# A feed-forward stage: its output bias added by GpSimd, and the norm weights and first two query weight blocks split before the stage

## The chip, the cores and the metric

The kernel runs on one core of a Trainium2 chip. Its metric is the device time of one execution in microseconds. TensorE multiplies, VectorE and ScalarE work on the products and the operands, GpSimd takes some element-wise work, SyncE starts the transfers.

## What is computed

Two layers of a model with 16 sequences of 32 tokens of width 512 (512 token rows), each with a cross-attention to a context of 512 rows per sequence, an attention, and a feed-forward part. The change touches the joint between the attention of layer 0, its feed-forward part and the cross-attention of layer 1. Cut to that:

```
x = x + attn0(layernorm(x))                      # ends in ctx @ Wo, 32 heads
n = layernorm(x)
routing = softmax(n @ gate_w.T)                  # 8 experts
in_scale, out_scale = routing @ in_channel_scale, routing @ out_channel_scale
x = x + ((n * in_scale) @ sign(weight).T * out_scale + bias)
n = layernorm(x)
q = rmsnorm(n @ Wq.T, q_norm_w)                  # 32 heads of 128
k = rmsnorm(ctx_4096 @ Wk.T, k_norm_w)           # 8 heads of 128
```

## The kernel before, in words

The kernel is written with one instruction stream per engine, in the order in which the engine runs it; semaphores tie them together (`wait_ge` on one side, `then_inc` on the other). Nothing reorders the streams. The token rows lie in four tiles of 128 rows (`TT` = 4, index t), held in `x`; the normalised rows are `xn`, and their transposes are kept as a pair of half-precision tensors, `xTh` (high) and `xTl` (low), so that three matmuls (`split3`, lines 592 to 594) give a product of single precision.

**A norm.** `update_and_norm(ve, update, p, r)` is the VectorE side of a residual update and the norm behind it, for the four tiles: `update(t)`, `norm_stats` (lines 1080, 1082, 1084: statistics), one tile later `norm_out` (line 1088), one more later `split_low_tile` (line 1104). Between them GpSimd takes the root (`ln_root`, line 2043), TensorE transposes (line 576), ScalarE makes the high half (`split_high`, line 1655).

**The end of attention 0.** TensorE runs `tiles_then_transposes`: the product of the last four heads for tiles 0, 1 and 2, then the transpose of tile 0, the product for tile 3, and the transposes of tiles 1, 2 and 3. VectorE's `l0_update(t)` (line 1290) adds the product to `x`. Ahead of it stand two fills (lines 1291 and 1292). ScalarE first makes the feed-forward's weights: the sign (line 1787, which waits for `f_loaded`, 11 small and large loads), three scalings of the channel scales (line 1790), the gate's high half (line 1791).

**The feed-forward stage.** VectorE makes the low halves of the gate (line 1296) and of the scales (line 1300), then the softmax over the experts (lines 1302 to 1319), copies the transposed routing (line 1321), scales `xn` (line 1325), adds the bias to tiles 0 and 1 of `x` (line 1327), makes the four low halves (`split_low(ve, 3)`), adds the bias to tiles 2 and 3 (line 1330). `ffn_update(t)` multiplies TensorE's product (lines 761 and 762) by the output scale, line 1335, and adds it to `x`, line 1338, in `update_and_norm(ve, ffn_update, 3, 4)`.

**The query projection.** `wqk` is the product of the two norm weights and a constant (lines 1342 and 1344). The 32 weight blocks `wqr` go through `NQ` = 4 buffers. `query_weight(n)` on ScalarE makes the high half of a block (line 1808), `query_weight(n)` on VectorE the low half (line 1349), TensorE's `qstep(n)` multiplies, ScalarE's `query_high` and VectorE's `query_low` (line 1354) take the product. TensorE waits for `q_low` of its block. The first two blocks are loaded right behind the feed-forward's weights.

```
            query_weight(0)
            query_weight(1)
            for n in range(NH):
                ...
                if n + 2 < NH:
                    query_weight(n + 2)
                ...
                query_low(n)
```

Of the kernel before, what the change touches and what calls it, by code (L numbers as in the profile page):

```python
# [8 lines left out]
ALU = mybir.AluOpType  # L9
ACT = mybir.ActivationFunctionType  # L10
# [9 lines left out]
TT = N // P  # L20
# [11 lines left out]
NH, NKV, HD = 32, 8, 128  # L32
# [5 lines left out]
WS = 64.0  # L38
QS = 16.0
# [21 lines left out]
def build(nc, A, out):  # L61
    ctx = ExitStack()
    with ctx:
        def sb(name, shape, dt=F32):
            return ctx.enter_context(nc.sbuf_tensor(name, shape, dt))

        def sem(name):
            return ctx.enter_context(nc.semaphore(name))
# [3 lines left out]
        x = sb("x", [P, TT, D])  # L72
# [26 lines left out]
        nrm = sb("nrm", [P, 2])  # L99
        wqk = sb("wqk", [P, 1])  # L100
# [4 lines left out]
        def view(size, dt=F32):  # L105
            words = size if dt in (F32, I32) else size // 4 if dt == U8 else size // 2
            v = area[:, taken[0]:taken[0] + words]
            taken[0] += words
            return v if dt == F32 else v.bitcast(dt)
# [17 lines left out]
        s = {n: sem(n) for n in names}  # L127
# [4 lines left out]
        wq_loaded = [sem(f"wq_loaded{i}") for i in range(4)]  # L132
# [46 lines left out]
        fbias = view(D)  # L179
# [72 lines left out]
        NQ = 4  # L252
# [7 lines left out]
        wqr = [view(KC * HD).rearrange("p (c n) -> p c n", c=KC) for _ in range(NQ)]  # L260
        wqh = [view(KC * HD, F16).rearrange("p (c n) -> p c n", c=KC) for _ in range(NQ)]
        wql = [view(KC * HD, F16).rearrange("p (c n) -> p c n", c=KC) for _ in range(NQ)]
# [64 lines left out]
        def bview(i, a, b):  # L327
            return bank[i][:, 0:a * b].rearrange("p (a b) -> p a b", a=a)
# [19 lines left out]
        def norm_at(p, t):  # L348
            return TT * 4 + NORMS.index((p, t)) + 1 if p >= 4 else TT * p + t + 1
# [727 lines left out]
        def norm_stats(ve, p, t):  # L1077
            n = norm_at(p, t)
            ve.wait_ge(s["x_ready"], n - TT) if p else ve.wait_ge(x_loaded[t], 16)
            ve.bn_stats(stats[:, t, :], x[:, t, :]).then_inc(s["ln_stats"], 1)  # L1080
            ve.wait_ge(s["ln_stats"], n)
            ve.bn_aggr(mv[:, t, :], stats[:, t, :]).then_inc(s["ln_aggr"], 1)
            ve.wait_ge(s["ln_aggr"], n)
            ve.tensor_scalar(vare[:, t:t + 1], mv[:, t, 1:2], EPS, 1.0, ALU.add, ALU.mult).then_inc(s["ln_var"], 1)  # L1084

        def norm_out(ve, p, t):
            ve.wait_ge(s["ln_rstd"], norm_at(p, t))
            ve.tensor_scalar(xn[:, t, :], x[:, t, :], mv[:, t, 0:1], rstd[:, t:t + 1], ALU.subtract, ALU.mult).then_inc(s["ln_out"], 1)  # L1088

        def update_and_norm(ve, update, p, r):  # L1090

            for t in range(TT + 2):
                if t < TT:
                    update(t)
                    norm_stats(ve, p, t)
                if 1 <= t <= TT:
                    norm_out(ve, p, t - 1)
                if t >= 2:
                    split_low_tile(ve, r, t - 2)

        def split_low_tile(ve, r, t):
            ve.wait_ge(s["xt_high"], TT * r + t + 1)
            tok = slice(t * P, (t + 1) * P)
            ve.tensor_tensor(xTl[:, :, tok], bview(t % 2, KC, P), xTh[:, :, tok], ALU.subtract).then_inc(s["xt_low"], 1)

        def split_low(ve, r):
            for t in range(TT):
                split_low_tile(ve, r, t)

        @block.vector  # L1110
        def _(ve):
# [178 lines left out]
                ve.scalar_tensor_tensor(out=x[:, t, :], in0=bank[ACC[t]][:], scalar=1.0 / (WS * PS), in1=x[:, t, :], op0=ALU.mult, op1=ALU.add).then_inc(s["x_ready"], 1)  # L1290
            ve.memset(fs16[0:KR], 0.0).then_inc(s["f_fill"], 1)
            ve.memset(rt3, 0.0).then_inc(s["f_fill"], 1)
            update_and_norm(ve, l0_update, 2, 2)

            ve.wait_ge(s["w_high"], NKV * NU + 1)
# [27 lines left out]
            for t in range(TT):  # L1323
                ve.wait_ge(s["f_inscale"], t + 1)
                ve.scalar_tensor_tensor(out=xn[:, t, :], in0=bank[4 + t][:], scalar=1.0 / (RS * FSC), in1=xn[:, t, :], op0=ALU.mult, op1=ALU.mult).then_inc(s["f_y"], 1)
            for t in range(2):
                ve.tensor_tensor(x[:, t, :], x[:, t, :], fbias, ALU.add).then_inc(s["f_bias"], 1)
            split_low(ve, 3)
            for t in range(2, TT):
                ve.tensor_tensor(x[:, t, :], x[:, t, :], fbias, ALU.add).then_inc(s["f_bias"], 1)  # L1330

            def ffn_update(t):
                ve.wait_ge(s["f_os"], t + 1)
# [3 lines left out]
                ve.wait_ge(s["f_bias"], t + 1)  # L1337
                ve.tensor_tensor(x[:, t, :], x[:, t, :], fos[t % 2], ALU.add).then_inc(s["x_ready"], 1)
            update_and_norm(ve, ffn_update, 3, 4)

            ve.wait_ge(s["f_loaded"], 176)
            ve.tensor_tensor(wqk[:], nrm[:, 0:1], nrm[:, 1:2], ALU.mult).then_inc(s["wqk_step"], 1)
            ve.wait_ge(s["wqk_step"], 1)
            ve.tensor_scalar(wqk[:], wqk[:], HD ** -0.5 * QS / WS, 0.0, ALU.mult, ALU.add).then_inc(s["wqk_step"], 1)
            ve.wait_ge(s["wqk_step"], 2)

            def query_weight(n):
                ve.wait_ge(s["q_high"], n + 1)
                ve.scalar_tensor_tensor(out=wql[n % NQ], in0=wqr[n % NQ], scalar=WS, in1=wqh[n % NQ], op0=ALU.mult, op1=ALU.subtract).then_inc(s["q_low"], 1)  # L1349

            def query_low(n):
                h = qhead(n)
# [3 lines left out]
            def query_norm(k):  # L1356
# [4 lines left out]
                ve.wait_ge(s["q_full"], k + 1)  # L1361
                ve.tensor_reduce(rqs[:, k * B:(k + 1) * B], qd, AX_X, ALU.add).then_inc(s["q_ln"], 1)

            query_weight(0)
            query_weight(1)
            for n in range(NH):
                if n == 12:
                    ve.wait_ge(s["f_loaded"], 240 + 64)
# [283 lines left out]
        def split_high(act, r):  # L1652
            for t in range(TT):
                act.wait_ge(s["transposed"], TT * r + t + 1)
                nc.scalar.activation(xTh[:, :, t * P:(t + 1) * P], bview(t % 2, KC, P), ACT.Copy).then_inc(s["xt_high"], 1)

        @block.scalar
        def _(act):
# [130 lines left out]
            for r in range(0, KR, 32):  # L1789
                nc.scalar.activation(fs16[r:r + E], fscale[r:r + E], ACT.Copy, scale=FSC).then_inc(s["f_sign"], 1)  # L1790
            nc.scalar.activation(fgh, fgw, ACT.Copy, scale=WS).then_inc(s["w_high"], 1)
            split_high(act, 2)
            act.wait_ge(s["s_sub"], NKV + 1)
            nc.scalar.activation(rt, rt, ACT.Exp).then_inc(s["s_exp"], 1)
# [6 lines left out]

            split_high(act, 4)

            def query_weight(n):
                act.wait_ge(wq_loaded[n % NQ], 16 * (n // NQ) + 16)
                if n >= NQ:
                    act.wait_ge(s["q_unit"], n - NQ + 1)
                nc.scalar.activation(wqh[n % NQ], wqr[n % NQ], ACT.Copy, scale=WS).then_inc(s["q_high"], 1)

            def query_high(n):  # L1810
                k, slot = n // G, n // G % 2 * G + n % G
                act.wait_ge(s["q_unit"], n + 1)
                if n >= 2:
                    act.wait_ge(s["q_sql"], n - 1)
                if k >= 2:
                    act.wait_ge(s["q_ss"], k - 1)
                nc.scalar.activation(sqh[slot], bank[n % NQ][:], ACT.Square, scale=1.0 / WS).then_inc(s["q_sqh"], 1)
                nc.scalar.activation(sqf[n % 2], bank[n % NQ][:], ACT.Square, scale=1.0 / WS).then_inc(s["q_sq"], 1)
                nc.scalar.activation(Qh[:, qhead(n)].rearrange("p b s -> p (b s)"), bank[n % NQ][:], ACT.Copy, scale=wqk[:, 0:1]).then_inc(s["qh_done"], 1)

            query_weight(0)
            query_weight(1)
            act.wait_ge(s["wqk_step"], 2)
            for n in range(NQ):
                query_weight(n + 2)
                query_high(n)
# [213 lines left out]
        def ln_root(pool, p, tiles=range(TT)):  # L2040
            for t in tiles:
                pool.wait_ge(s["ln_var"], norm_at(p, t))
                pool.tensor_tensor(rstd[:, t:t + 1], vare[:, t:t + 1], neghalf[:, t:t + 1], ALU.pow).then_inc(s["ln_rstd"], 1)  # L2043

        @block.gpsimd
        def _(pool):
# [28 lines left out]
            def group(g, last):  # L2075
                for u in range(NU):
                    if u + LEAD - 1 < NU:
                        w_low(u + LEAD - 1, g)
                    elif not last:
                        w_low(u + LEAD - 1 - NU, g + 1)  # L2080
                    if u >= 1:
                        rope_sum(u - 1, g)
# [2 lines left out]
                group(g, False)  # L2085
            group(NKV - 1, True)
            ln_root(pool, 2)
            ln_root(pool, 3)

            def query_squares(n):  # L2090
# [175 lines left out]
```

## Time and profile before

| | us |
|---|---|
| median of 3 runs | 1589.55 (1587.58 to 1590.46) |
| the profiled execution's own time | 1586.91 |
| its span in the profile | 1585.1 |
| TensorE busy | 1496.3 (94%) |
| VectorE busy | 1063.8 (67%) |
| ScalarE busy | 904.2 (57%) |
| GpSimd busy | 475.1 (30%) |
| mean granted clock of TensorE | 0.976 |

The span is the time from the first to the last instruction of one execution that the hardware profiler recorded; all starts are counted from its beginning. In the rows the engines are PE (TensorE), PEld (its weight loads), DVE (VectorE), ACT (ScalarE), POOL (GpSimd). A matmul's end is modelled: it overlaps the next one's start. "idle before" is how long the engine had stood idle ahead of an instruction, and "<-" names what ended that. The granted clock is 1.00 at 2.4 GHz and 0.50 at 1.2 GHz.

### The profile page before, as it was taken

To read this page: it belongs to the slowest core of one execution; us is meant where nothing else is said; L and a number is where in the kernel's file an instruction comes from. 1 tells how busy PE (TensorE), PEld (TensorE's weight loads), DVE (VectorE), ACT (ScalarE), POOL (GpSimd) and SP (SyncE) were. 2 spreads that over 40 slices of the span, in tenths; PEclk is the share of its full clock that TensorE was granted. 3 is DMA by queue.
4 is the path that set the end of the run, shared out by engine and by line. 5 is a ranking of instruction groups with operands and counts; after the bars stand their busy time and mean duration, and the time that the engine had idled before them with its cause. 6 is when DMAs were issued, how large, how long until landed. Compare 5 with 4: busy or idle time off the path is not lost. (4 is left out here: it accounts for less than half of the span.)

```text
span 1585.1 us, 28443 instructions
## 1 busy us (share of the span) xinstructions
PE 1496.3 (94%) x11348; PEld 758.7 (48%) x11348; DVE 1063.8 (67%) x1945; ACT 904.2 (57%) x1646; POOL 475.1 (30%) x360
## 2 busy tenths in 40 slices
PE   3599998987999999999999999999999999999799
PEld 1256665443444445454545454444444444455444
DVE  6688997666756766776777677766766666655522
ACT  5567774334876665657475657565656665443312
POOL 1188881001543332322232223222322322011000
PEclk9899998998999999999999999999999999999899
DMA  9644543842323333433343334334332345501032
GB/s 338 230 137 147 149 146 120 290 132 74 100 87 94 94 74 94 100 94 74 91 104 83 75 85 108 86 76 92 96 93 73 74 94 132 187 2 42 21 100 86
DMA packets 210652, 173.22 MB, mean 109 GB/s; under 512 B 145543, under 2 KB 154152, under 8 KB 208344
## 3 DMA queue, kind: packets, MB, share of 16 engines
q1 hardware_dynamic: 209224, 171.32, 39.0%
q8 instruction: 89, 1.46, 0.4%
q14 instruction: 43, 0.35, 0.1%
q10 hardware_dynamic: 1296, 0.09, 0.1%
HBM read 128.08 MB, written 9.73 MB: 87 GB/s over the span
## 5 line engine op out<-in xcount | busy, mean ns | idle before, releaser
L593 PE MATMUL bank<-area 128*128 128x512 f16 (+2 forms) x1664 | 483.1, 317 | 0.0
L592 PE MATMUL bank<-area 128*128 128x512 f16 (+2 forms) x1664 | 480.7, 318 | 1.5 <-DVE area L1209 0.8
L594 PE MATMUL bank<-area 128*128 128x512 f16 (+2 forms) x1664 | 481.5, 317 | 0.0
L2117 POOL TENSOR_TENSOR area<-area 128x512 f16<-128x512 f32 x128 | 148.9, 1163 | 297.0 <-ACT area L1859 297.0
L592 PEld LDWEIGHTS bank<-area 128*128 128x128 f16 (+1 forms) x1664 | 154.2, 97 | 145.9 <-issue 15.3
L594 PEld LDWEIGHTS bank<-area 128*128 128x128 f16 (+1 forms) x1664 | 154.3, 97 | 120.8
L593 PEld LDWEIGHTS bank<-area 128*128 128x128 f16 (+1 forms) x1664 | 154.4, 98 | 113.5
L1866 ACT ACTIVATE area<-bank 128x512 f16<-128x512 f32 x128 | 76.6, 598 | 220.9 <-PE bank L594 218.7
L1398 DVE SCALAR_TENSOR_TENSOR area<-bank,area 128x512 f16<-128x512 f32 x128 | 88.5, 691 | 153.0 <-ACT area L1860 153.0
L1401 DVE SCALAR_TENSOR_TENSOR area<-bank,area 128x512 f16<-128x512 f32 x128 | 88.1, 688 | 92.3 <-ACT area L1866 92.3
L1858 ACT ACTIVATE area<-bank 128x512 f16<-128x512 f32 x128 | 79.9, 624 | 91.6 <-PE bank L594 91.6
L2121 POOL TENSOR_TENSOR area<-area 128x512 f16<-128x512 f32 x33 | 39.2, 1187 | 282.5 <-ACT area L1899 282.5
L592 PE MATMUL bank<-xTh,area 128*128 128x512 f16 x288 | 111.5, 387 | 5.8 <-DVE area L1349 2.5
L593 PE MATMUL bank<-xTl,area 128*128 128x512 f16 x288 | 111.1, 386 | 0.0
L594 PE MATMUL bank<-xTh,area 128*128 128x512 f16 x288 | 110.9, 385 | 0.0
L2043 POOL TENSOR_TENSOR rstd<-vare,neghalf 128x1 f32<-128x1 f32 x24 | 19.1, 798 | 277.2 <-DVE vare L1084 277.2
L592 PE MATMUL bank<-area,Qh 128*128 128x512 f16 x256 | 98.8, 386 | 3.3 <-DVE Ql L1217 3.3
L1417 DVE SCALAR_TENSOR_TENSOR area<-bank,rqs,area 128x512 f32<-128x512 f32 x128 | 95.6, 747 | 7.3 <-DVE area L1417 0.5
L593 PE MATMUL bank<-area,Qh 128*128 128x512 f16 x256 | 98.8, 386 | 0.0
L594 PE MATMUL bank<-area,Ql 128*128 128x512 f16 x256 | 98.6, 385 | 0.0
L839 PE MATMUL bank<-area 128*32 128x512 f16 x1536 | 94.5, 380 | 1.0 <-DVE area L1398 0.5
L1884 ACT ACTIVATE area<-area 128x512 f32<-128x512 f32 x128 | 91.5, 726 | 4.8 <-DVE area L1423 4.8
(228 smaller groups left out, 2782.8 us busy)
## 6 DMA issues: line engine op xcount, KB each, us to landing
area<-in_ctx SPq DMA_DIRECT2D x16, 1024.0 KB, 11.6
xn<-in_ctxT SPq DMA_DIRECT2D x16, 1024.0 KB, 4.9
area<-in_g_q SPq DMA_DIRECT2D x33, 256.0 KB, 2.9
g_pairs<-area SPq DMA_DIRECT2D x33, 256.0 KB, 2.1
Qh<-g_pairs SPq DMA_DIRECT2D x33, 256.0 KB, 2.7
area<-in_qw_q SPq DMA_DIRECT2D x32, 256.0 KB, 2.9
area<-in_scales_q SPq DMA_DIRECT2D x32, 256.0 KB, 3.7
area<-in_qw_o SPq DMA_DIRECT2D x32, 256.0 KB, 3.7
```

Source lines behind the costliest of these rows:

```text
L592: nc.tensor.matmul(ps, lh, rh, start=first, stop=False)
L593: nc.tensor.matmul(ps, lh, rl, start=False, stop=False)
L594: return nc.tensor.matmul(ps, ll, rh, start=False, stop=last)
L839: mm = nc.tensor.matmul(o[j * S:(j + 1) * S, :], lo[:, h, :], ro[:, hh, j, :], start=(p3 == 0), stop=(p3 == 2))
L1398: ve.scalar_tensor_tensor(out=Kl[:, hh, u, :], in0=ps[:], scalar=1.0 / WS, in1=Kh[:, hh, u, :], op0=ALU.mult, op1=ALU.subtract).then_inc(s ...
L1401: ve.scalar_tensor_tensor(out=Vl[:, u - G, o], in0=ps[:], scalar=1.0 / WS, in1=Vh[:, u - G, o], op0=ALU.mult, op1=ALU.subtract).then_inc(s ...
L1417: ve.scalar_tensor_tensor(out=tmp[:, g, :], in0=bank[3 + g % 2][:], scalar=rqs[:, col(g)], in1=R, op0=ALU.mult, op1=ALU.mult).then_inc(s[" ...
L1858: nc.scalar.activation(ksqh[:, u, :], ps[:], ACT.Square, scale=1.0 / WS).then_inc(s["q_sqh"], 1)
L1866: nc.scalar.activation(Vh[:, u - G, hh * 512:hh * 512 + 512], ps[:], ACT.Copy, scale=1.0 / WS).then_inc(s["u_high"], 1)
L1884: nc.scalar.activation(tmp[:, g, :], tmp[:, g, :], ACT.Exp, bias=nmaxx[:, g:g + 1], accum_out=sumx[:, g:g + 1]).then_inc(s["sc_exp"], 1)
L2117: pool.tensor_tensor(ksql[:, j, :], ksq[j % 2], ksqh[:, j, :], ALU.subtract).then_inc(s["q_sql"], 1)
L2121: pool.tensor_tensor(gl16, gf, gh16, ALU.subtract).then_inc(s["w_low"], 1)
```

## The change

Four edits, in the streams of three engines; the mathematics stays the same.

- VectorE: `wqk` and `query_weight` of blocks 0 and 1 stand ahead of `update_and_norm(ve, l0_update, 2, 2)`, behind the two fills, with a wait for `f_loaded`.
- VectorE: the four adds of the bias are gone.
- ScalarE: `query_weight` of blocks 0 and 1 stand behind the gate's high half, ahead of `split_high(act, 2)`.
- GpSimd: the four adds of the bias stand behind `ln_root(pool, 2)`, each waiting for `norm_out` of its tile, which reads `x` without the bias.

```
@@ VectorE
             ve.memset(rt3, 0.0).then_inc(s["f_fill"], 1)
+            ve.wait_ge(s["f_loaded"], 176)
+            ve.tensor_tensor(wqk[:], nrm[:, 0:1], nrm[:, 1:2], ALU.mult).then_inc(s["wqk_step"], 1)
+            ve.wait_ge(s["wqk_step"], 1)
+            ve.tensor_scalar(wqk[:], wqk[:], HD ** -0.5 * QS / WS, 0.0, ALU.mult, ALU.add).then_inc(s["wqk_step"], 1)
+            ve.wait_ge(s["wqk_step"], 2)
+
+            def query_weight(n):
+                ve.wait_ge(s["q_high"], n + 1)
+                ve.scalar_tensor_tensor(out=wql[n % NQ], in0=wqr[n % NQ], scalar=WS, in1=wqh[n % NQ], op0=ALU.mult, op1=ALU.subtract).then_inc(s["q_low"], 1)
+
+            query_weight(0)
+            query_weight(1)
             update_and_norm(ve, l0_update, 2, 2)
...
-            for t in range(2):
-                ve.tensor_tensor(x[:, t, :], x[:, t, :], fbias, ALU.add).then_inc(s["f_bias"], 1)
             split_low(ve, 3)
-            for t in range(2, TT):
-                ve.tensor_tensor(x[:, t, :], x[:, t, :], fbias, ALU.add).then_inc(s["f_bias"], 1)
...
             update_and_norm(ve, ffn_update, 3, 4)
...
-            query_weight(0)
-            query_weight(1)
             for n in range(NH):
@@ ScalarE
             nc.scalar.activation(fgh, fgw, ACT.Copy, scale=WS).then_inc(s["w_high"], 1)
+            query_weight(0)
+            query_weight(1)
             split_high(act, 2)
...
-            query_weight(0)
-            query_weight(1)
             act.wait_ge(s["wqk_step"], 2)
@@ GpSimd
             ln_root(pool, 2)
+            pool.wait_ge(s["f_loaded"], 176)
+            for t in range(TT):
+                pool.wait_ge(s["ln_out"], 2 * TT + t + 1)
+                pool.tensor_tensor(x[:, t, :], x[:, t, :], fbias, ALU.add).then_inc(s["f_bias"], 1)
             ln_root(pool, 3)
```

The definitions of `wqk` and of the two `query_weight` functions move with their first calls.

VectorE, ahead of the first update of attention 0, before and now (`area` is the large scratch tensor that holds the weights; line numbers behind a + are the changed kernel's):

```order
 L1291 MEMSET area 96x512
 L1292 MEMSET area 128x384
+L1294 TENSOR_TENSOR wqk<-nrm 128x1 [waits f_loaded]
+L1296 TENSOR_SCALAR wqk<-wqk 128x1 [waits wqk_step]
+L1301 SCALAR_TENSOR_TENSOR area<-area 128x512 [waits q_high,wqk_step]
+L1301 SCALAR_TENSOR_TENSOR area<-area 128x512 [waits q_high]
 L1290 SCALAR_TENSOR_TENSOR x<-bank,x 128x512 [waits oproj_done]
```

Four instructions now stand between the fills and `l0_update(0)`, two of them with a wait for ScalarE.

ScalarE at the same place, in the changed kernel:

```order
L1783 ACTIVATE area<-area 128x2048 [waits f_loaded]
L1786 ACTIVATE area<-area 8x1024 [waits f_fill]
L1786 ACTIVATE area<-area 8x1024 x2
L1787 ACTIVATE area<-area 128x32
L1793 ACTIVATE area<-area 128x512 [waits wq_loaded0]
L1793 ACTIVATE area<-area 128x512 [waits wq_loaded1]
L1651 ACTIVATE xTh<-bank 128x4x128 [waits transposed] x4
```

The two copies of line 1793, whose `q_high` VectorE waits for, are new here; they stand behind the five instructions for the feed-forward's weights.

GpSimd between the two roots, in the changed kernel:

```order
L2040 TENSOR_TENSOR rstd<-vare,neghalf 128x1 [waits ln_var] x4
L2088 TENSOR_TENSOR x<-x,area 128x512 [waits ln_out,f_loaded]
L2088 TENSOR_TENSOR x<-x,area 128x512 [waits ln_out] x3
L2040 TENSOR_TENSOR rstd<-vare,neghalf 128x1 [waits ln_var] x4
L2097 TENSOR_TENSOR area<-area 128x512 [waits q_sq,q_sqh] x8
```

Before, the eight roots followed one another; now the four adds stand between the fourth and the fifth.

## Rows read from the trace of the kernel before

**Rows 1.** The page: busy us and share of the span of each engine.
```profile
PE 1496.3 (94%) x11348; PEld 758.7 (48%) x11348; DVE 1063.8 (67%) x1945; ACT 904.2 (57%) x1646; POOL 475.1 (30%) x360
```

**Rows 2.** Busy time by stretch: us, length, each engine (instructions), clock, DMA share, GB/s.
```profile
343.00:348.00 5.00, 1.86 (x13) 1.15 (x11) 4.06 (x9) 1.79 (x3) 0.78 (x1) 1.00 0.00 0
...
349.00:353.00 4.00, 1.73 (x49) 1.62 (x47) 2.57 (x11) 0.23 (x1) 0.00 (x0) 0.50 0.01 4
...
373.00:380.00 7.00, 2.17 (x8) 1.45 (x9) 5.66 (x13) 2.98 (x6) 0.78 (x1) 0.50 0.39 90
380.00:383.00 3.00, 2.99 (x8) 1.05 (x9) 1.07 (x2) 0.00 (x0) 0.00 (x0) 0.50 0.99 395
```

**Rows 3.** Timeline of VectorE, 335 to 349 us: start, us, instruction, idle before.
```profile
335.23 0.62 DVE L1290 SCALAR_TENSOR_TENSOR x<-bank,x 128x512 f32<-128x512 f32 x1
...
337.53 0.69 DVE L1290 SCALAR_TENSOR_TENSOR x<-bank,x 128x512 f32<-128x512 f32 x1 [0.54 <-PE bank L594]
...
339.27 0.54 DVE L1088 TENSOR_SCALAR xn<-x,mv,rstd 128x512 f32<-128x512 f32 x1
...
343.15 0.69 DVE L1290 SCALAR_TENSOR_TENSOR x<-bank,x 128x512 f32<-128x512 f32 x1 [0.15 <-PE bank L594]
...
348.47 0.18 DVE L1296 SCALAR_TENSOR_TENSOR area<-area 128x32 f16<-128x32 f32 x1
```

**Rows 4.** Timeline of ScalarE, 335 to 380 us.
```profile
335.34 1.91 ACT L1787 ACTIVATE area<-area 128x2048 f16<-128x2048 f32 x1 [1.78 <-DMA nrm<-in_k_norm_w]
337.15 3.20 ACT L1790 ACTIVATE area<-area 8x1024 f16<-8x1024 f32 x3
340.38 0.23 ACT L1791 ACTIVATE area<-area 128x32 f16<-128x32 f32 x1
...
378.06 1.75 ACT L1808 ACTIVATE area<-area 128x512 f16<-128x512 f32 x3
```

**Rows 5.** Timeline of TensorE, the last product's tiles 2 and 3.
```profile
339.70 0.38 PE L594 MATMUL bank<-area,Ql 128*128 128x512 f16 x1
...
340.36 0.38 PE L592 MATMUL bank<-area,Qh 128*128 128x512 f16 x1
```

**Rows 6.** Timelines of VectorE, ScalarE and TensorE around the four adds.
```profile
357.47 1.28 DVE L1327 TENSOR_TENSOR x<-x,area 128x512 f32<-128x512 f32 x2
358.67 1.49 DVE L1104 TENSOR_TENSOR xTl<-bank,xTh 128x512 f16<-128x512 f32 x2
...
362.21 1.28 DVE L1330 TENSOR_TENSOR x<-x,area 128x512 f32<-128x512 f32 x2
363.41 0.68 DVE L1335 TENSOR_TENSOR area<-bank,area 128x512 f32<-128x512 f32 x1
...
357.99 0.60 ACT L1655 ACTIVATE xTh<-bank 128x512 f16<-128x512 f32 x1 [6.83 <-PE bank L576]
...
362.28 0.38 PE L762 MATMUL bank<-area,xTl 128*128 128x512 f16 x1
```

**Rows 7.** Busy time by stretch, around a fall of the clock early in the kernel.
```profile
31.00:34.00 3.00, 0.82 (x4) 0.19 (x2) 2.90 (x4) 1.03 (x2) 0.00 (x0) 1.00 1.04 385
...
35.00:38.00 3.00, 2.36 (x8) 0.90 (x10) 2.96 (x4) 2.23 (x2) 1.76 (x1) 0.50 1.05 388
```

**Rows 8.** Timelines of VectorE and TensorE at the start of the query projection.
```profile
378.20 0.69 DVE L1104 TENSOR_TENSOR xTl<-bank,xTh 128x512 f16<-128x512 f32 x1 [0.37 <-ACT xTh L1655]
...
379.18 1.90 DVE L1349 SCALAR_TENSOR_TENSOR area<-area 128x512 f16<-128x512 f32 x3
...
380.01 0.58 PE L592 MATMUL bank<-xTh,area 128*128 128x512 f16 x1 [2.48 <-DVE area L1349]
```

**Rows 9.** Timelines of VectorE and GpSimd in the query projection.
```profile
405.44 1.68 DVE L1349 SCALAR_TENSOR_TENSOR area<-area 128x512 f16<-128x512 f32 x1
...
404.30 1.16 POOL L2096 TENSOR_TENSOR area<-area 128x512 f16<-128x512 f32 x1 [1.43 <-ACT area L1818]
405.42 1.16 POOL L2105 TENSOR_TENSOR area<-xn,area 128x512 f16<-128x512 f32 x1
```

More of the change, by code:

```diff
@@ L1339, in _ @@
             update_and_norm(ve, ffn_update, 3, 4)
[L1341 to L1349, printed above, removed]
             def query_low(n):
@@ L1791, in _, with query_weight @@
             nc.scalar.activation(fgh, fgw, ACT.Copy, scale=WS).then_inc(s["w_high"], 1)
+            def query_weight(n):
+                act.wait_ge(wq_loaded[n % NQ], 16 * (n // NQ) + 16)
+                if n >= NQ:
+                    act.wait_ge(s["q_unit"], n - NQ + 1)
+                nc.scalar.activation(wqh[n % NQ], wqr[n % NQ], ACT.Copy, scale=WS).then_inc(s["q_high"], 1)
+            query_weight(0)
+            query_weight(1)
             split_high(act, 2)
@@ L1802, in _ @@
             split_high(act, 4)
[L1804 to L1808, printed above, removed]
             def query_high(n):
```

## The prediction

> **What bounds the kernel now.** I read the busy line of the page first: TensorE is busy for 94% of the span [rows 1], so outside a few joints a change on another engine is worth nothing. The change lies in one such joint, from about 335 to 380 us, where the first attention's output projection ends, the feed-forward stage runs, and the second attention's query projection begins. The second view is the busy time by stretch [rows 2]: between 343 and 348 us TensorE is busy for 1.86 us of 5.0, between 349 and 353 for 1.73 of 4.0, between 373 and 380 for 2.17 of 7.0. Here VectorE is busy for 4.06 of 5.0 and 5.66 of 7.0: a chain through VectorE, with short hops to GpSimd (`ln_root`), TensorE (transposes) and ScalarE (`split_high`), sets the pace. What lengthens that chain by a microsecond lengthens the kernel by one, since TensorE has to run its whole query projection afterwards. The third view is the timeline of each engine, of which the steps below are made.
>
> **Part 1: the two query weights and the norm weights ahead of the stage.** In the changed order VectorE does `wqk` (two instructions) and the low halves of query weights 0 and 1 before `l0_update(0)`. Before, the update started at 335.23 [rows 3]. VectorE now first waits for what ScalarE has to give. ScalarE waited for the last of the feed-forward's loads and began the sign of the weights at 335.34 [rows 4]; three scalings follow from 337.15, each of 8 partitions x 1024 elements, 3.20 us together, then the gate's high half at 340.38 for 0.23. Only behind these stand the two new `query_weight` copies. An instruction there starts 0.03 to 0.1 before the one ahead ends (337.15 against 335.34 + 1.91), so the first copy starts at about 340.56. Three such copies took 1.75 us elsewhere [rows 4]: with the same overlap, 0.56 us from start to start and 0.63 for one. The first high half is done at about 341.20, the second at 341.76. The low halves cost VectorE 1.90 us for three [rows 8], so 0.61 us from start to start: they run from 341.24 to about 342.46. `l0_update(0)` starts at 342.46 instead of 335.23, **7.2 us late**. The two `wqk` instructions (about 0.4 us) vanish in that wait. The loads don't decide all of it: ScalarE had waited 1.78 us for them before 335.34, so had they landed at once, the whole would come 1.8 us sooner and `l0_update(0)` still 5.4 us late.
>
> What is queued behind the waiting VectorE? TensorE. Its product for token tile 2 ends with the matmul that started at 339.70 [rows 5]; its next work in order is the transpose of `xn` tile 0, which needs `l0_update(0)`, the statistics and `norm_out(0)`, and only behind that transpose stands the product for tile 3. Before, `norm_out(0)` started at 339.27, 4.04 us after the update, of which 0.54 was a wait for TensorE [rows 3], which is now gone. So it starts at 342.46 + 3.50 = 345.96. The product for tile 3 started 1.09 us after it (340.36 against 339.27) [rows 3, 5]: 347.05. The update of tile 3 came 2.79 us after that (343.15 against 340.36) [rows 3, 5]: 349.84. From there to the gate's low half it took 5.32 us (343.15 to 348.47) [rows 3]: 355.16. At full clock this part costs 355.16 - 348.47 = **+6.7 us**: waits for TensorE inside the old chain absorb only half a microsecond.
>
> **The clock.** TensorE will stand completely idle from about 340.0 to 346.6. The granted clock fell from 2.4 to 1.2 GHz after 34 us, with only 0.82 us of work in the three before [rows 7], and again before 349, when since 343 TensorE had worked 1.86 us of five [rows 2]. So it falls in an idle stretch of 6.6 us too, and the work that follows starts at half speed. After the restarts at 35 and at 380 the clock stood at 0.50 for about 3 us [rows 2, 7], in which half of the speed is lost, 1.5 us. If the whole of transpose and product ran at half speed it would be 0.4 + 2.6 us, some 3.0. I take +1.8, nearer to the 3 us restarts. Ends: 0 and +3.0.
>
> **Part 2: the bias on GpSimd.** Two adds stood ahead of `split_low(ve, 3)`, at 357.47, for 1.28 us; but the split behind them needs ScalarE's high half, which began at 357.99 and takes 0.60 [rows 6]. The adds were over at 358.67 to 358.75, and without them the split could start at 358.6: at most 0.1, counted as nothing, hidden by that copy. The second pair stood at 362.21, and `ffn_update(0)` followed at 363.41, though TensorE's last matmul of that tile started at 362.28 and ended 0.38 later, at 362.66 [rows 6]. Without the adds the update starts at about 362.75: **-0.7 us**, and VectorE paces the four tiles from there. GpSimd's four adds are 4 x 1.16 us by its subtraction of the same width [rows 9], 4.6 us. They begin behind the `ln_root` of tile 3, whose update comes at about 351.6 in the sum so far, so near 354, and end near 359; `ffn_update(0)` comes ten microseconds later than 362.75, near 372. If that cover were gone, what is late next would be `ffn_update(0)`.
>
> They aren't free beside VectorE, though. At 405.44 a VectorE subtraction with two SBUF inputs took 1.68 us where GpSimd had started an operation of its own at 405.42 [rows 9]; three undisturbed ones took 1.90 together [rows 8]. So a start just behind GpSimd's costs 1.0 us. In the 4.6 us in which GpSimd now adds, VectorE finishes the norm and runs the gate's low half and the low half of the scales, both with two SBUF inputs. Bounds: 0 (no meeting) and 4.6 (each add blocks once for its length). I take one full block and half of another, **+1.5 us**, because two such instructions are on the path there.
> The Trainium skill, page "SBUF — State Buffer", section "SBUF: two separate sides", speaks against this move: VectorE and GpSimd share a port pair as an exclusive lock, and an instruction in VectorE's 2-port mode is blocked as well as one with two SBUF inputs. By it `norm_out(3)`, one input only, would be blocked too and the sum 1.0 us larger; no row here shows such an instruction blocked (the row above agrees for two inputs).
>
> **Part 3: the start of the query projection.** The last split of the norm started at 378.20 and ended at 378.89; then VectorE did `wqk` and the weights from 379.18, and TensorE began at 380.01 [rows 8]. With weights 0 and 1 ready it begins at about 379.0: **-1.0 us**. From then on TensorE paces itself; the weight of block 2, first in both queues now, is due a block later and covered. The query weights' loads 4 and later may be issued a little sooner, at SyncE's place behind the context load; they are not waited for.
>
> **Sum.** 6.7 + 1.8 + 1.5 - 0.7 - 1.0 = +8.3 us. Against the profiled execution (1586.91 us, span 1585.1) that is 1595.2. That execution was 2.6 us below the median of the runs, 1589.55; on the median I forecast **1597.8 us**, 0.5% slower.
>
> **Rivals.**
> *The clock holds* (0.13): TensorE restarts at 2.4 GHz. For it: the fall waited longer at 343 to 349 than at 31 to 35. Against it: there transposes were in between, here nothing. +6.5, 1596.1.
> *GpSimd blocks VectorE at each of its four adds* (0.15), the lock of the page above taken at full length: 4.0 us instead of 1.5, +10.8, 1600.4. Against it: four instructions would each have to start just behind an add.
> *The second clock loss* (0.08): the shifted stage meets its 32 matmuls at 1.2 GHz; 8 of them took 3.0 us at that clock [rows 2] instead of 1.7, and the first two tiles' updates wait: +2.0 more, 1599.9.
> *The cover* (0.04), the faster side: the two subtractions stand in time that VectorE would wait anyway, and both bias pairs count in full (2.6) with the 1.0 of part 3: -3.6, 1586.0. It decides if ScalarE gives `q_high` before about 334; the row that shows it starting the sign at 335.34 speaks against it.
> *Given back* (0.08): part of the 7.2 us is hidden (loads landing early, -1.8; no fall of the clock; no blocking): 4.9 - 1.7 = +3.2 and less, 1592.7 and below.
> *The change doesn't do what it says* (0.02): the adds on GpSimd come so late that `ffn_update(0)` waits for them. They would have to be 13 us later than worked out; with 15, the last 2 us count: +10.3, 1599.9.
> The forecast itself has 0.50.
>
> **How the numbers follow.** A measurement of this kernel tells about 0.2%, 3.2 us, from no change. Faster needs the cover: 0.04. Same takes "given back": 0.08. All else is slower: 0.88. The range runs from the lower ends (+3.2, 1592.8) to the upper ones without stacking them all (6.7 + 3.0 + 4.6 - 1.7 = 12.6, 1602.2, rounded to 1602.5); it leaves out the cover, half of "given back" and stacked losses.
>
> **What would show it.** In the profile after: VectorE idle some 5 us before its first low half of a query weight, released by ScalarE's copy; `l0_update(0)` near 342.5; TensorE idle for over 6 us before the first transpose, and a granted clock near 0.5 at its restart; the gate's low half near 358; GpSimd adds between 354 and 360, with a VectorE instruction beside them stretched to over 1 us; no add between the splits and `ffn_update(0)`; TensorE within 0.2 us of the last split at the query projection. I am wrong if `l0_update(0)` starts before 338, or if a later stage takes back more than 2 us.

## The result, and the profile after

The changed kernel takes 1602.47 us (median of 4 runs, 1602.36 to 1602.97) against 1590.01 us before (median of 4, 1587.58 to 1592.51): **12.5 us slower, ratio 1.008, 95% interval 1.0067 to 1.0093**. Its profiled execution took 1602.97 us, with a span of 1601.1. The text above forecast 1597.8 us: the right way, but 8.3 us where 12.5 were measured, just inside the upper end of the range (1602.5).

The page of the changed kernel (busy us and share of the span; then the granted clock in 40 slices):

```profile
PE 1507.8 (94%) x11348; PEld 762.0 (48%) x11348; DVE 1064.2 (66%) x1941; ACT 903.5 (56%) x1646; POOL 479.4 (30%) x364
...
PEclk9799998986999999999999999999999999998899
```

TensorE is 11.5 us busier with the same matmuls [rows 1]: some of them ran at the lower clock. Now the stage, on VectorE (timeline; start, us, instruction, idle before and what ended it):

```profile
336.14 0.38 DVE L1292 MEMSET area<- 128x384 f32 x1
336.70 0.16 DVE L1294 TENSOR_TENSOR wqk<-nrm 128x1 f32<-128x1 f32 x1 [0.18 <-DMA nrm<-in_k_norm_w]
...
342.59 1.29 DVE L1301 SCALAR_TENSOR_TENSOR area<-area 128x512 f16<-128x512 f32 x2 [5.54 <-ACT area L1793]
343.80 0.68 DVE L1290 SCALAR_TENSOR_TENSOR x<-bank,x 128x512 f32<-128x512 f32 x1
...
352.99 0.69 DVE L1290 SCALAR_TENSOR_TENSOR x<-bank,x 128x512 f32<-128x512 f32 x1 [2.40 <-PE bank L594]
...
355.78 1.40 DVE L1088 TENSOR_SCALAR xn<-x,mv,rstd 128x512 f32<-128x512 f32 x1
357.11 0.68 DVE L1104 TENSOR_TENSOR xTl<-bank,xTh 128x512 f16<-128x512 f32 x1
...
359.17 0.40 DVE L1308 SCALAR_TENSOR_TENSOR area<-area 128x32 f16<-128x32 f32 x1
359.61 2.23 DVE L1312 SCALAR_TENSOR_TENSOR area<-area 8x1024 f16<-8x1024 f32 x1
361.86 0.19 DVE L1314 TENSOR_SCALAR area<-bank 128x32 f32<-128x32 f32 x1
```

Three things are to be seen. VectorE stands idle for 5.54 us ahead of its first low half, released by ScalarE's copy. The update of tile 3 (352.99), which waited 0.15 us for TensorE before [rows 3], waits 2.40. And instructions are over their length: `norm_out(3)` at 355.78 takes 1.40 us where the same line took 0.54 [rows 3], the low half of the scales at 359.61 takes 2.23 where it took 1.22, and the gate's low half (359.17) 0.40 where it took 0.18. The scales' line before:

```profile
348.68 1.22 DVE L1300 SCALAR_TENSOR_TENSOR area<-area 8x1024 f16<-8x1024 f32 x1
```

ScalarE and then GpSimd at the same place (their timelines):

```profile
336.70 1.91 ACT L1783 ACTIVATE area<-area 128x2048 f16<-128x2048 f32 x1 [1.93 <-DMA nrm<-in_k_norm_w]
338.52 3.19 ACT L1786 ACTIVATE area<-area 8x1024 f16<-8x1024 f32 x3
...
341.87 1.13 ACT L1793 ACTIVATE area<-area 128x512 f16<-128x512 f32 x2
```
```profile
355.64 5.11 POOL L2088 TENSOR_TENSOR x<-x,area 128x512 f32<-128x512 f32 x4
```

The two copies stand where they were expected, behind 5.2 us of other work. GpSimd's four adds run from 355.64 to 360.75, and both long instructions of VectorE begin inside that.

TensorE (timeline), and its busy time and clock in two stretches:

```profile
347.86 1.11 PE L576 MATMUL bank<-ident,xn 128*128 128x128 f32 x4 [6.57 <-DVE xn L1088]
348.77 0.63 PE L592 MATMUL bank<-area,Qh 128*128 128x512 f16 x1
```
```profile
345.00:348.00 3.00, 0.14 (x1) 0.14 (x2) 2.83 (x9) 0.00 (x0) 1.12 (x2) 0.50 0.01 3
...
372.00:375.00 3.00, 3.00 (x11) 1.57 (x11) 1.38 (x2) 2.17 (x4) 0.00 (x0) 0.50 0.00 0
```

TensorE idles for 6.57 us, the granted clock falls to 1.2 GHz, and the product for tile 3 starts with matmuls of 0.63 us. Between 372 and 375, in the feed-forward's matmuls, the clock is at 0.50 as well. The profile before had the low clock in its routing too [rows 2], but the clock was back at 2.4 GHz for these matmuls (the last one of tile 0 took 0.38 us [rows 6]):

```profile
360.00:368.00 8.00, 7.82 (x40) 3.70 (x38) 7.05 (x13) 3.37 (x6) 0.55 (x1) 1.00 0.00 0
```

To compare profiles I use marks on VectorE, counted from the second fill (line 1292), which started at 334.93 in the kernel before:

```profile
334.93 0.38 DVE L1292 MEMSET area<- 128x384 f32 x1
```

The table gives for each kernel the mark's time since its own fill, less the same time before. `U0`, `U3`: updates of tiles 0 and 3 of attention 0. `gate`: the gate's low half. `logits`: the first reading of the routing's logits. `F0`: `ffn_update(0)`. `Q0`: the first `query_low`. The last column is the time from the last matmul of the cross-attention's scores-times-values group (line 839's) to the end of the span, less the same before, far behind everything that was changed. All worked out from one profile of each kernel.

| kernel | U0 | U3 | gate | logits | F0 | Q0 | tail |
|---|---|---|---|---|---|---|---|
| the change | +7.4 | +8.6 | +9.5 | +10.4 | +11.5 | +11.1 | +3.6 |
| e11, the change again | +6.9 | +7.9 | +8.7 | +9.6 | +10.6 | +10.1 | +4.0 |
| e1, adds alone | 0.0 | 0.0 | +1.3 | +2.3 | +3.5 | +3.6 | +3.1 |
| e2, weights alone | +7.7 | +9.9 | +10.4 | +10.4 | +11.0 | +10.3 | +0.3 |
| e3, low halves behind the norm | 0.0 | 0.0 | +3.9 | +3.9 | +4.9 | +4.4 | +3.7 |
| e4, adds late | +7.0 | +8.1 | +8.1 | +8.1 | +7.5 | +7.0 | +3.8 |
| e5, spare matmuls | +7.3 | +6.8 | +8.1 | +9.0 | +8.2 | +7.5 | 0.0 |
| e8, wait alone | +6.9 | +8.3 | +8.3 | +8.3 | +8.3 | +8.3 | +3.0 |
| e10, copies first | +1.8 | +1.3 | +2.1 | +3.0 | +4.3 | +3.9 | +3.8 |
| e6, gaps | 0.0 | 0.0 | +0.5 | +0.5 | +1.1 | +0.4 | +3.7 |
| e9, spare alone | 0.0 | 0.0 | +0.5 | +1.0 | +1.0 | -1.0 | +1.3 |
| e7, gaps and spare | 0.0 | 0.0 | 0.0 | +0.8 | -1.8 | -4.8 | -0.2 |

One thing lies ahead of all these marks: the fill itself. It starts 1.2 us later in the change's profile than before, and -0.3 to +2.1 us in the others, but 5.0 us (e5), 5.5 us (e9) and 4.6 us (e7) later in the three kernels with spare matmuls, though none of those matmuls stands ahead of it:

```profile
339.48 0.38 DVE L1301 MEMSET area<- 128x384 f32 x1
```

(the fill of e7). Why is open. In these three the stage and the tail are therefore not the whole of the profile's difference.

### The profile page after: what moved, and what is told of

It reads as the page before. It is cut to its first block and busy times, and to the rows that moved or that the text cites. A ratio compares the mean times of both kernels' runs of the same rounds, so it can differ in the third digit from the quotient of the medians.

```text
span 1601.1 us, 28444 instructions
## 1 busy us (share of the span) xinstructions
PE 1507.8 (94%) x11348; PEld 762.0 (48%) x11348; DVE 1064.2 (66%) x1941; ACT 903.5 (56%) x1646; POOL 479.4 (30%) x364
```

## The experiments

Theory Q: VectorE's wait for ScalarE, in its queue ahead of the first update, and the fall of TensorE's clock behind it make the loss; blocked instructions beside GpSimd's adds make a smaller part. Rival L: the adds on GpSimd are the main cost. Medians stand beside the kernel before on the same chip; before had medians of 1589.43 (e1 to e4), 1590.14 (e5 to e8) and 1590.29 us (e9 to e11).

**e1, the adds alone.** The change's GpSimd part on the kernel before.

```
-            for t in range(2):
-                ve.tensor_tensor(x[:, t, :], x[:, t, :], fbias, ALU.add).then_inc(s["f_bias"], 1)
             split_low(ve, 3)
-            for t in range(2, TT):
-                ve.tensor_tensor(x[:, t, :], x[:, t, :], fbias, ALU.add).then_inc(s["f_bias"], 1)
@@ GpSimd, behind ln_root(pool, 2)
+            pool.wait_ge(s["f_loaded"], 176)
+            for t in range(TT):
+                pool.wait_ge(s["ln_out"], 2 * TT + t + 1)
+                pool.tensor_tensor(x[:, t, :], x[:, t, :], fbias, ALU.add).then_inc(s["f_bias"], 1)
```

> The bias adds on GpSimd as in the change, the query weights where they were before. Theory Q (VectorE's wait for ScalarE ahead of the first update, and the fall of TensorE's clock behind it, make the loss): two VectorE instructions are blocked for about 1 us each (+1.9), the second pair of adds is saved (-0.7): +1.2 us, near 1591. Rival L (the adds beside VectorE are the main cost): +5 us or more, 1595 and above.

1591.57 us, ratio 1.0004 (0.9992 to 1.0017): no difference that can be told. Rival L falls: its 5 us lie outside the interval. The timeline of VectorE shows both blocked instructions:

```profile
346.32 1.40 DVE L1088 TENSOR_SCALAR xn<-x,mv,rstd 128x512 f32<-128x512 f32 x1
...
350.17 1.17 DVE L1296 SCALAR_TENSOR_TENSOR area<-area 128x32 f16<-128x32 f32 x1
351.37 1.22 DVE L1300 SCALAR_TENSOR_TENSOR area<-area 8x1024 f16<-8x1024 f32 x1
```

Here it is the gate's low half that is blocked, 1.17 us for 0.18, and the scales behind it keep their 1.22. The logits are 2.3 us late, and Q0 3.6, where +1.2 was expected: `ffn_update(0)` waited for TensorE at the lower clock, as in the change. So in this profile the adds alone do cost; over all twelve runs that can't be told from nothing.

**e2, the weights alone.** The change without its GpSimd part, the adds on VectorE as before.

```
@@ against the change, GpSimd (VectorE gets its four adds back)
-            pool.wait_ge(s["f_loaded"], 176)
-            for t in range(TT):
-                pool.wait_ge(s["ln_out"], 2 * TT + t + 1)
-                pool.tensor_tensor(x[:, t, :], x[:, t, :], fbias, ALU.add).then_inc(s["f_bias"], 1)
```

> The query weights and the norm weights as in the change, the bias adds on VectorE as before. Theory Q: the first update of attention 0 still 7.3 us late, TensorE's restart at half clock, no blocked instruction: about +11 us, 1601. Rival L: under +7 us, below 1597. If the matmuls of the feed-forward stage meet a full clock in this arrangement, 1.8 us less.

1598.0 us, ratio 1.0048 (1.003 to 1.0066), 8.6 us slower. By the stage the theory's number holds (+10.4 at the logits, +10.3 at Q0); the median is lower, between the two theories' numbers, and the tail of this profile is 3 us shorter than the change's. Its update of tile 3 is later than the change's (+9.9 against +8.6), without anything blocked: TensorE's clock stayed low for longer behind the restart.

**e3, low halves behind the norm.** `wqk` and VectorE's two low halves stand behind `update_and_norm(ve, l0_update, 2, 2)` instead of ahead of it.

```
@@ against the change, VectorE (the lines of wqk move in the same way)
-            query_weight(0)
-            query_weight(1)
             update_and_norm(ve, l0_update, 2, 2)
+            query_weight(0)
+            query_weight(1)
```

> The change, with VectorE's wqk and two low halves moved behind the norm of attention 0; ScalarE's copies and GpSimd's adds as in the change. Theory Q: the wait is gone, the four instructions (1.6 us) stand ahead of the gate's low half: +1.6 +1.9 (blocked) -0.7 -1.0 = +1.8 us, near 1592. Rival L: at least half of the 12.5 us stays, 1596 or more. Rival S (ScalarE's two copies ahead of the transposes' high halves cost): +1.2 us more than Q says, 1593, with TensorE waiting for the high half of tile 0.

1596.29 us, ratio 1.0032 (1.002 to 1.0044), half of the change's loss. The update isn't late any more, but of the 10.5 us that were expected to go, 6.2 went: the profile has +3.9 at the gate where +3.5 stood in the sum, and then loses at F0 (+4.9), where -0.7 had been counted, and in the tail. The numbers fall between Q and L; that L isn't the reason is e1's to say. Its VectorE timeline:

```profile
351.63 1.13 DVE L1295 TENSOR_TENSOR wqk<-nrm 128x1 f32<-128x1 f32 x1
352.80 0.15 DVE L1297 TENSOR_SCALAR wqk<-wqk 128x1 f32<-128x1 f32 x1
352.99 1.29 DVE L1302 SCALAR_TENSOR_TENSOR area<-area 128x512 f16<-128x512 f32 x2
```

A multiplication of one column, 0.15 us elsewhere, takes 1.13 us beside GpSimd's last add. Rival S falls: the update of tile 3 is not late at all (U3 0.0), and behind the first one each of ScalarE's high halves waited for TensorE's transposes, the last one 1.78 us, not for the copies.

**e4, the adds late.** The change, with GpSimd's adds waiting for VectorE's scaling of `xn` (`f_y`), after which VectorE works from PSUM with one operand.

```
-                pool.wait_ge(s["ln_out"], 2 * TT + t + 1)
+                pool.wait_ge(s["f_y"], t + 1)
```

> The change, with each of GpSimd's adds waiting for VectorE's scaling of xn of its tile, so that they run where VectorE reads PSUM with one operand. Theory: no instruction of VectorE over its length, norm_out(3) back from 1.40 to 0.54 us and the low half of the scales from 2.23 to 1.22: -1.9 us against the change, 1600.6. If the blocked instructions were covered anyway: 1602.5. Rival L: 1597 or less.

1599.95 us, ratio 1.0068 (1.005 to 1.0087), 2.5 us under the change's median where 1.9 was expected. The instructions are back at their lengths (timelines of VectorE, then of GpSimd), and from U3 to the logits nothing is added (+8.1, +8.1):

```profile
353.77 0.54 DVE L1088 TENSOR_SCALAR xn<-x,mv,rstd 128x512 f32<-128x512 f32 x1
...
356.51 1.22 DVE L1312 SCALAR_TENSOR_TENSOR area<-area 8x1024 f16<-8x1024 f32 x1
```
```profile
363.74 4.94 POOL L2088 TENSOR_TENSOR x<-x,area 128x512 f32<-128x512 f32 x4 [10.08 <-DVE xn L1337]
```

The blocked instructions cost 10.4 - 8.6 = 1.8 us in the change: shown, between those two marks. This profile also met its feed-forward matmuls at full clock, and there the saved pair of adds shows as it was worked out: +8.1 to +7.5.

**e5, spare matmuls.** The change, with 28 matmuls in TensorE's idle stretch whose result nobody reads.

```
+        def spare(n, b=7):
+            for _ in range(n):
+                nc.tensor.matmul(bank[b][:], onesm[:], Qh[:, 0:1, :, :].rearrange("p o b s -> p (o b s)"), start=True, stop=True)
...
+                if t == 2:
+                    spare(28)
                 if t >= 2:
                     transpose_tile(pe, r, "ln_out", base, 1, t - 2)
```

> The change, with 28 spare matmuls of 512 columns (their result is not used) on TensorE in the idle stretch ahead of the transpose of tile 0. Theory: TensorE's clock doesn't fall there, transposes and product for tile 3 run at full speed, update of tile 3 at +6.7 us against the kernel before instead of +8.6; the rest as in the change: 2 us less, 1600.5. If the clock were not what sets that second part: as the change, 1602.5; if the spare matmuls run over, more.

1597.78 us, ratio 1.0045 (1.0033 to 1.0057): 4.7 us under the change's median, more than the 2 expected. TensorE, then VectorE, in their timelines:

```profile
344.94 6.21 PE L585 MATMUL bank<-Qh,onesm 128*128 128x512 f16 x28
351.64 0.66 PE L576 MATMUL bank<-ident,xn 128*128 128x128 f32 x4 [0.49 <-DVE xn L1094]
```
```profile
354.93 0.69 DVE L1296 SCALAR_TENSOR_TENSOR x<-bank,x 128x512 f32<-128x512 f32 x1 [0.55 <-PE bank L600]
```

The transposes take 0.66 us instead of 1.11, and the update of tile 3 comes at +6.8 us, the +6.7 that the prediction's steps gave for a clock that doesn't fall. So the fall there costs 8.6 - 6.8 = 1.8 us. From U0 to U3, less the same in e5, it is 1.8 us in the change, 1.5 in e11, 1.6 in e4, 2.0 in e8 and 2.8 in e2. The other 2.9 us of the median aren't the restart's: in this profile the feed-forward's matmuls ran at full clock, so F0 lost nothing more (+8.2 against +11.5), and the tail was 3.6 us shorter, while the fill came 3.8 us later than in the change. That the spare matmuls made the later two isn't shown.

**e8, the wait alone.** The kernel before, ScalarE's copies as in the change, and on VectorE nothing but a wait.

```
             ve.memset(rt3, 0.0).then_inc(s["f_fill"], 1)
+            ve.wait_ge(s["q_high"], 2)
             update_and_norm(ve, l0_update, 2, 2)
```

> The kernel before, with ScalarE's two copies placed as in the change and one bare wait for them on VectorE ahead of the first update; the low halves, wqk and the bias adds stay at their old places. Theory Q: the wait alone makes the first update 6 us late (7.3 less the two subtractions), TensorE idles over 5 us and its clock falls: +8 to +10 us, 1598 to 1600. If VectorE's own work ahead of the update were the cost: +1 us, 1591.

1596.66 us, ratio 1.0042 (1.0029 to 1.0054): 6.5 us slower without one instruction more ahead of the update, which came at

```profile
344.19 0.69 DVE L1290 SCALAR_TENSOR_TENSOR x<-bank,x 128x512 f32<-128x512 f32 x1 [6.78 <-ACT area L1799]
```

after 6.78 us of idleness. The stage's +8.3 at Q0 lies in the expected +8 to +10; the median is 1.3 below it.

**e10, the copies first.** The change, with ScalarE's two copies ahead of the sign, the scalings and the gate's high half.

```
+            query_weight(0)
+            query_weight(1)
             act.wait_ge(s["f_loaded"], 176)
             nc.scalar.activation(fsg, fw, ACT.Sign).then_inc(s["f_sign"], 1)
```

> The change, with ScalarE's two query copies ahead of the sign, the scalings and the gate's high half (5.2 us of work that nobody needs so early). Theory Q: VectorE waits for the loads and two copies only, its first update comes 2.4 us late instead of 7.4, TensorE idles under 2 us and its clock doesn't fall there; the blocked instructions stay: stage +1.8 +1.9 and the loss at the feed-forward's matmuls, in all +3 to +5 us, 1593 to 1595, 8 us below the change. If the two low halves or the adds were the main cost: within 3 us of the change, 1600.

1596.47 us, ratio 1.0027 (1.0014 to 1.0041): 5.9 us under e11 on the same chip, where 8 were expected. The wait shrank as it should (VectorE's timeline):

```profile
337.63 1.29 DVE L1301 SCALAR_TENSOR_TENSOR area<-area 128x512 f16<-128x512 f32 x2 [0.34 <-ACT area L1786]
338.84 0.68 DVE L1290 SCALAR_TENSOR_TENSOR x<-bank,x 128x512 f32<-128x512 f32 x1
```

U3 was 1.3 us late instead of 8.6. So of the 11.1 us in the stage 7.2 go with the order of ScalarE's queue alone (11.1 against 3.9 at Q0; 6.2 against e11).

**e11, the change again.**

> The change itself, beside the two above on one chip, since executions differ by a few us in how long TensorE's clock is low outside the stage: 1598 to 1603, median near 1601; the stage's marks (first update +7.3, update of tile 3 +8.6, gate's low half +9.5 us against the kernel before) within 0.7 us of the first profile.

1602.37 us, ratio 1.0073 (1.0057 to 1.0088). The marks named in the expectation are 0.5 to 0.8 us below the first profile's, a little more than expected, and F0 and Q0 0.9 and 1.0; the median is the first one's.

**e6, gaps.** The same work at places where its engine waits.

```
@@ ScalarE
             nc.scalar.activation(rt, rt, ACT.Exp).then_inc(s["s_exp"], 1)
+            query_weight(0)
+            query_weight(1)
@@ VectorE, around the copy of the transposed routing
+            ve.tensor_tensor(wqk[:], nrm[:, 0:1], nrm[:, 1:2], ALU.mult).then_inc(s["wqk_step"], 1)
...
+            query_weight(0)
             ve.wait_ge(s["f_turned"], 1)
             ve.tensor_copy(rT[0:KR, :], bank[3][0:KR, :]).then_inc(s["f_rT"], 1)
+            query_weight(1)
@@ GpSimd, ahead of each add
+                pool.wait_ge(s["f_y"], t + 1)
```

> The same work, placed where its engine waits: ScalarE's two copies behind the exponential of the routing, VectorE's wqk and low half 0 ahead of the copy of the transposed routing, low half 1 behind it, GpSimd's adds each waiting for the scaling of xn of its tile. Theory: no term of loss is left, the pair of adds (-0.7) and the start of the projection (-1.0) are won: -1.7 us, 1588. If a term of loss was missed (the copies, the adds at any place): 1590 or more. Blocked instructions beside the adds would show as VectorE times over 1 us.

1591.36 us, ratio 1.0008 (0.9999 to 1.0017): no gain, against an expected -1.7. Nothing is blocked and nothing waits at the new places, but in this profile the clock was low from the end of the first norm through the feed-forward's matmuls:

```profile
346.00:364.00 18.00, 12.13 (x86) 7.78 (x87) 12.99 (x30) 5.68 (x11) 5.46 (x5) 0.53 0.00 1
```

and so `ffn_update(0)` waited 1.26 us for TensorE:

```profile
365.15 0.69 DVE L1343 TENSOR_TENSOR area<-bank,area 128x512 f32<-128x512 f32 x1 [1.26 <-PE bank L762]
```

That wait is as long as the pair of adds that left VectorE's queue (1.28 us before [rows 6]): with TensorE at the low clock nothing was gained by taking it out.

**e9 and e7, spare matmuls in the waits of the stage**, on the kernel before and on e6: 6 ahead of the gate's product, 9 and 4 around the transpose of the routing, 8, 11 and 4 among the transposes of the second norm.

```
+            spare(6)
             pe.wait_ge(s["xt_low"], 2 * TT)
...
             mm.then_inc(s["f_logits"], 1)
+            spare(9)
...
             mm.then_inc(s["f_turned"], 1)
+            spare(4)
...
-            transposes(pe, 4, "ln_out", 3 * TT)
+            for t, n in enumerate((8, 11, 0, 4)):
+                transpose_tile(pe, 4, "ln_out", 3 * TT, 1, t)
+                spare(n, 4)
```

> The kernel before, with the spare matmuls of e7 and nothing else moved. Theory: most of e7's gain is the clock's: 1587 to 1588, e7 (1586.5) a little below by the pair of adds and the start of the projection (1.7 us at full clock). If the placement made the gain, 1590; if both are needed, above 1590.

> As e6, with spare matmuls also in TensorE's waits of the stage: 6 ahead of the gate's product, 9 and 4 around the transpose of the routing, 8, 11 and 4 among the transposes of the second norm. Theory: the clock stays at 2.4 GHz from 335 to 395; the rows of before at 1.2 GHz there (20 us, of which some 9 with TensorE working on the path) give 3 to 4 us: 1584 to 1585. If the clock's losses in that stage are hidden behind VectorE: as e6, 1588. If spare matmuls delay the work behind them: above e6.

e9: 1589.5 us, ratio 0.9996 (0.9985 to 1.0006), no difference, where 1587 to 1588 was expected. e7: **1586.5 us, ratio 0.9968 (0.9956 to 0.998)**, faster than both kernels: 3.6 us less than before, 16 less than the change. Against the medians that is less than the expected 5 to 6. The clock in the profile of e7, by stretch:

```profile
350.00:360.00 10.00, 9.19 (x82) 4.92 (x83) 7.58 (x22) 2.46 (x5) 0.38 (x1) 0.83 0.01 2
360.00:370.00 10.00, 8.77 (x47) 4.58 (x46) 8.51 (x15) 3.96 (x7) 5.50 (x5) 1.00 0.01 2
370.00:380.00 10.00, 8.57 (x45) 4.33 (x44) 9.30 (x21) 2.51 (x5) 2.35 (x3) 1.00 0.10 26
380.00:390.00 10.00, 9.45 (x45) 4.13 (x43) 4.13 (x7) 6.12 (x12) 2.31 (x2) 1.00 0.66 211
```

It is low once, in the routing, and then stays at 2.4 GHz into the query projection, where the kernel before ran at 0.50 from 373 to 383 [rows 2]. The feed-forward's update is 1.8 us early, the first `query_low` 4.8. Neither part does it alone, by the medians of e6 and e9. In their profiles e6 has the places but the low clock; e9 has the spare matmuls, but the first four of the feed-forward's matmuls still took 0.63 us, and VectorE's adds and weights are in the way. How the two parts add up isn't shown. Nor does e7's profile show its whole gain: the 4.8 us of the stage are nearly used up by the 4.6 us by which its fill came later, and the span is 1584.8 against 1585.1 us before. That e7 is faster rests on the medians.

## Why the prediction was right and wrong

**Right: the wait.** VectorE's first update was forecast 7.2 us late, for the reason that its queue stands behind ScalarE's weights; it was 7.4 (6.9 in e11), and e8 and e10 show the wait and ScalarE's order to be the cause. The update of tile 3 at full clock was put at +6.7; e5 has +6.8.

**Right: the clock at the restart.** +1.8 was taken, 1.8 measured (the change against e5; 1.5 to 2.8 in the other profiles), so "the clock holds" fell. To have the size to the tenth is partly luck.

**Right in size, wrong in its make-up: the blocking.** +1.5 was taken for one and a half blocks of instructions with two inputs; measured 1.8 (e4), from `norm_out(3)` with one input (+0.9) and from the low halves of the gate and the scales (+0.9 together). The Trainium skill, page "SBUF — State Buffer", section "SBUF: two separate sides", had the first of these: an instruction in 2-port mode is blocked as well; the trace agrees, 1.40 us against 0.54. By it the sum would have had +2.5, a little over what came. The rival by which all four adds block (4.0 us) was too much.

At the logits the forecast stood at +10.0 and the profile at +10.4 (e11: +9.6). What failed lies behind.

**Wrong: "-0.7 us, and VectorE paces the four tiles from there".** The step took the feed-forward's matmuls at the clock of the profile before. In the change they ran at 1.2 GHz, `ffn_update(0)` waited 1.79 us for TensorE, and the mark went from +10.4 to +11.5: +1.1 instead of -0.7. The prediction had this as a rival, "the second clock loss", at a chance of 0.08. In the profiles of the change, e1, e3, e6, e10 and e11 it happened: `ffn_update(0)` waited 1.26 to 1.92 us for TensorE. In e2 and e9 the first matmuls took 0.63 us too, but VectorE's second pair of adds filled the wait. In e4, e5, e7, e8 and the profile before all of tile 0 ran at 0.38 us. So the low clock was met in eight of thirteen profiles, e1 and e6 with a stage barely shifted among them, and the term took the rarer case for granted. In the change that is 1.8 us. Why the clock rises in time in one execution and not in another is open.

```profile
376.16 0.69 DVE L1343 TENSOR_TENSOR area<-bank,area 128x512 f32<-128x512 f32 x1 [1.79 <-PE bank L762]
```

**Mis-sized: "-1.0 us" at the query projection.** TensorE did start within 0.1 us of the last split (timelines of VectorE, then of TensorE, in the change):

```profile
390.95 0.69 DVE L1104 TENSOR_TENSOR xTl<-bank,xTh 128x512 f16<-128x512 f32 x1 [0.36 <-ACT xTh L1651]
```
```profile
391.70 0.61 PE L592 MATMUL bank<-xTh,area 128*128 128x512 f16 x1 [1.42 <-DVE xTl L1104]
```

but of the 1.0 us only 0.4 was left at the first `query_low` (+11.5 to +11.1). It came 6.6 us behind TensorE's start (398.31 against 391.70), where before it came 6.0 us behind (385.99 against 380.01). The clock was back 4.3 us behind the start, at 396, against 3 us before [rows 2]:

```profile
395.00:396.00 1.00, 1.00 (x4) 0.36 (x3) 0.00 (x0) 0.00 (x0) 0.00 (x0) 0.50 0.95 328
396.00:397.00 1.00, 1.00 (x6) 0.48 (x5) 0.00 (x0) 0.38 (x1) 0.00 (x0) 0.99 0.84 326
```

An earlier start is worth less while the clock is low. The stage as a whole lost 11.1 us (10.1 in e11), not 8.3.

**Not in the sum: the tail.** Behind the cross-attention, where nothing was changed, the profile of the change is 3.6 us longer. Busy time and clock there, of the kernel before and then of the change:

```profile
1326.50:1455.00 128.50, 122.91 (x1435) 67.28 (x1428) 74.93 (x156) 55.37 (x100) 17.26 (x19) 1.00 0.30 92
1455.00:1485.60 30.60, 20.63 (x468) 13.37 (x466) 18.88 (x44) 13.34 (x24) 3.07 (x3) 0.78 0.10 31
```
```profile
1338.90:1467.40 128.50, 123.65 (x1289) 66.36 (x1281) 73.25 (x151) 55.21 (x100) 16.13 (x18) 0.97 0.28 87
1467.40:1501.60 34.20, 24.27 (x633) 15.90 (x623) 21.12 (x50) 13.33 (x24) 3.62 (x4) 0.76 0.15 49
```

With 12.4 us of shift (1.2 ahead of the fill, 11.1 in the stage) the same work ends 16.0 us later, with the clock at 0.97 instead of 1.00 in the first stretch and longer at the low level in the second. The tail is 3 us or more longer in eight of the twelve other profiles (the change, e1, e3, e4, e6, e8, e10, e11) and between -0.2 and +1.3 us in four (e2, e5, e7, e9), e1 and e6 showing that it doesn't take a slower kernel; runs of the kernel before spread from 1587.4 to 1596.4. On the medians the difference of the change is 12.5 - 11.1 = 1.4 us beyond its stage (2.0 by e11). Why a shifted stage should leave the longer tail more often than the kernel before is open: no run fixed the clock there.

The faster side, "the cover", fell, with ScalarE's sign beginning at 336.70; so did "the change doesn't do what it says": the adds were done 15 us ahead of `ffn_update(0)`.

## What to carry to other kernels

Work moved "ahead of need" goes into a queue, and its waits go with it: read what the producer of its operand has in front of it at that moment. Here two subtractions of 1.3 us waited 5.5 us, and everything behind them too. In a stretch where TensorE works in bursts, a gap can cost twice, once as idle time (6.57 us here) and once at the restart (1.5 to 2.8 us), and what a saved microsecond on another engine is worth depends on the clock at which TensorE meets the next burst; before trusting a small gain, look at more than one profile. An engine's free time isn't free where its instructions block another engine's: GpSimd's adds blocked nothing once they stood beside VectorE's work from PSUM (e4).

## What the runs showed of the hardware

- An instruction of one column (128x1, two SBUF inputs) is blocked beside a GpSimd add as long as a wide one: 1.13 us for 0.15 (e3). One of 128x512 with a PSUM input keeps its 0.68 us in the middle of the adds (357.11 in the change).
- The adds pay too: four took 5.11 us in the change beside blocked instructions, 4.94 in e4.
- 28 idle-time matmuls whose result nobody reads made the change 4.7 us faster (e5, median against median); 1.8 us of it is the restart they prevented, the rest isn't assigned.
- Executions of one kernel on one chip differ by up to 9 us (1587.4 to 1596.3), and the differences go with the granted clock: of 63 executions of the kernel before, the twelve fastest had a mean of 0.975 or 0.976, the twelve slowest (1592.9 and more) 0.971 to 0.974.
